# Another order of the row pairs in attention, with the row transfers on ScalarE's queue

**Trace summary.** The page is one execution under the profiler, slowest core; times in us unless marked ns, Lnnn a source line. Parts: engine busy times, 40 slices in busy tenths (PEclk is TensorE's granted clock), DMA queues, the critical chain, the costliest instruction groups (busy, mean ns, idle before and its releaser), DMA issues. The chain is left out here.

```text
span 1488.0 us, 17349 instructions
## 1 busy us (share of the span) xinstructions
PE 1340.4 (90%) x6320; PEld 622.9 (42%) x6320; DVE 854.5 (57%) x1247; ACT 543.2 (37%) x528; POOL 783.4 (53%) x670
## 2 busy tenths in 40 slices
PE   4899987889998987999999988889989999889997
PEld 2344443344444433444454534434444443334443
DVE  5454656766765446577633255678766554654552
ACT  4413244343344332445420232534333443233331
POOL 5426456256666552677650355655555565444543
PEclk9999998999999999999999998989999999989998
DMA  7986635455566799899659574343566787986542
GB/s 186 215 213 234 198 102 163 128 165 154 163 181 163 184 215 241 236 221 235 168 121 206 186 238 150 102 144 101 152 182 193 204 220 180 229 207 151 148 128 71
DMA packets 385333, 263.30 MB, mean 177 GB/s; under 512 B 310976, under 2 KB 343488, under 8 KB 382944
## 3 DMA queue, kind: packets, MB, share of 16 engines
q1 hardware_dynamic: 366112, 237.81, 61.9%
q10 hardware_dynamic: 19136, 24.38, 5.1%
HBM read 127.40 MB, written 59.77 MB: 126 GB/s over the span
## 5 line engine op out<-in xcount | busy, mean ns | idle before, releaser
L541 PE MATMUL ring<-region,rings 128*128 128x512 f16 x1920 | 431.1, 384 | 26.9 <-DMA rings<-rings 22.1
L541 PE MATMUL ring<-xh,rings 128*128 128x512 f16 x1536 | 356.8, 391 | 45.5 <-DMA rings<-rings 37.3
L541 PE MATMUL ring<-region 128*128 128x512 f16 (+3 forms) x1920 | 372.8, 357 | 26.3 <-DMA region<-xh 26.2
L541 PEld LDWEIGHTS ring<-region,rings 128*128 128x128 f16 x1920 | 189.0, 99 | 261.7 <-issue 32.7
L541 PEld LDWEIGHTS ring<-region 128*128 128x128 f16 x1920 | 185.2, 101 | 209.3 <-issue 35.9
L541 PEld LDWEIGHTS ring<-xh,rings 128*128 128x128 f16 x1536 | 153.0, 101 | 234.4 <-issue 59.4
L810 DVE TENSOR_TENSOR rings<-temps,rings 128x1024 f16<-128x1024 f32 x80 | 150.8, 1886 | 81.8 <-ACT rings L1054 81.8
L541 PE MATMUL ring<-even,rings 128*128 128x512 f16 x768 | 175.9, 387 | 11.3 <-DVE xio L841 11.3
L841 DVE SCALAR_TENSOR_TENSOR xio<-ring,coef,xio 128x512 f32<-128x512 f32 x164 | 118.0, 746 | 88.8 <-PE ring L541 85.5
L1181 POOL TENSOR_SCALAR veps<-mv 128x1 f32<-128x1 f32 x128 | 55.0, 430 | 209.4 <-DVE mv L691 207.4
L1054 ACT ACTIVATE rings<-temps 128x1024 f16<-128x1024 f32 x80 | 83.8, 1051 | 140.6 <-POOL temps L1245 87.6
(11 more groups left out here) (100 smaller groups left out, 1246.0 us busy)
## 6 DMA issues: line engine op xcount, KB each, us to landing
xio<-in_L_attn_x SPq DMA_DIRECT2D x48, 1024.0 KB, 6.0
xio<-in_L_attn_x SPq DMA_DIRECT2D x32, 512.0 KB, 4.6
x_rows<-xio SPq DMA_DIRECT2D x16, 1024.0 KB, 6.0
region<-x_rows SPq DMA_DIRECT2D x32, 512.0 KB, 4.7
out_x<-region SPq DMA_DIRECT2D x32, 512.0 KB, 5.4
energies<-xio SPq DMA_DIRECT2D x56, 256.0 KB, 3.8
rings<-in_L_ffn_weight SPq DMA_DIRECT2D x16, 512.0 KB, 5.6
weights<-rings SPq DMA_DIRECT2D x16, 512.0 KB, 6.6
```

The source lines that it names most:

```text
L541: mm = nc.tensor.matmul(ps, lhs[u], rhs[v], start=first and n == 0, stop=last and n == 2, skip_group_check=onto)
```

**Starting point.**

| | before |
|---|---|
| median of 3 runs | 1486.68 us (1478.9 to 1486.74) |
| profiled execution, time / span | 1489.81 / 1488.0 us |
| PE busy | 1340.4 us (90%) |
| DVE / ACT / POOL busy | 57% / 37% / 53% |
| mean granted TensorE clock | 0.96 of full speed |
| turns of the left operands | 144 of them on SyncE's queue, 4.3 us median to landing |

**Task.**

```python
x = L0_attn_x                                   # (2, 2048, 1024) f32
a = layernorm(x)
energy = einsum('bit,bjt->bij', a, a)           # symmetric
attention = softmax(max(energy) - energy)
x = x + layernorm(gamma * einsum('bij,bjt->bit', attention, a) + a)
f = layernorm(x)
y = f @ weight.T + bias + lora                  # lora: rank 16, adapter by batch
x = x + layernorm(y)
```

**Modification.** The pair handled at place m is SEQ[m], in the order 0, 1, 7, 6, 5, 4, 3, 2. The pair without later columns (7) now comes third, and the last one (2) has later columns, whose sums the VectorE takes in a new function. The x1 rows are stored by place, so the feed-forward follows the same order and only the output addresses are mapped. Three transfers of each pair (the accumulator rows, the residual rows, the x1 store) move from SyncE's queue to ScalarE's; the residual load goes from step 6 of its pair to step 1 of the next.

```diff
+    SEQ = (0, 1, 7, 6, 5, 4, 3, 2)
+    MORE = [sum(1 for q in range(p + 1) if SEQ[q] < NP - 1) for p in range(NP)]
+    TILE = [2 * SEQ[i // 2] + i % 2 for i in range(NT)]
...
-                sp.dma_start(out_tiles[b * NT + i], y[:, i % 2, :]).then_inc(out_dma[i % 2], DMA)
+                sp.dma_start(out_tiles[b * NT + TILE[i]], y[:, i % 2, :]).then_inc(out_dma[i % 2], DMA)
...
-                load_acc(b, 0)
...
-                            turn_left(h + 2, m + (s >= 5))
+                            turn_left(h + 2, SEQ[m + (s >= 5)])
...
-                        if s == 4:
-                            if m:
-                                store_x1(b, m - 1)
-                            if m + 1 < NP:
-                                load_acc(b, m + 1)
-                        if s == 6:
-                            load_res(b, m)
...
-                    lhs = [left_t[:, h % 3, 2 * n + u, :] if n <= m else left[:, h % 3, n, u, :] for u in range(2)]
+                    lhs = [left_t[:, h % 3, 2 * n + u, :] if n <= SEQ[m] else left[:, h % 3, n, u, :] for u in range(2)]
...
+            def sum_below(b, m):
+
+                q = SEQ[m]
+                if q == NP - 1:
+                    return
+                dve.wait_ge(exp_done, 2 * (b * NP + m) + 2)
+                if b or m:
+                    dve.wait_ge(one_t, b * (NP - 1) + MORE[m] - 1)
+                for r in range(2):
+                    nc.vector.tensor_reduce(cs[:, r, :], strip[m % 2][:, r, 2 * q + 2:NT, :].rearrange("p j n -> p n j"), AX.X, ALU.add)\
+                      .then_inc(cs_done, 1)
...
+                        if s == 5 and m == NP - 2:
+                            sum_below(b, NP - 1)
...
+            def load_acc(b, m):
+                if m < 2:
+                    act.wait_ge(rl_done, 3 * (b * NP + NP - 1 + m))
+                else:
+                    act.wait_ge(x1_done, b * NT + 2 * (m - 1))
+                act.dma_start(acc[:, m % 2, :, :], x_pairs[b * NP + SEQ[m]]).then_inc(acc_dma[m % 2], DMA)
+
+            def load_res(b, m):
+                if m:
+                    act.wait_ge(x1_dma, DMA * (b * NP + m))
+                else:
+                    wait_energies(act, b, NE - 1)
+                act.dma_start(x_res[:, :, :], x_pairs[b * NP + SEQ[m]]).then_inc(res_dma, DMA)
+
+            def store_x1(b, m):
+                act.wait_ge(x1_done, b * NT + 2 * m + 2)
+                act.dma_start(x1d[b * NP + m], x_res[:, :, :]).then_inc(x1_dma, DMA)
...
-                        if m == 0 and s == 1:
-                            norm_acc(b, 0)
+                        if m == 0 and s == 0:
+                            load_acc(b, 0)
+                        if s == (0 if m else 1):
+                            norm_acc(b, m)
+                        if s == 1 and m:
+                            load_res(b, m - 1)
...
-                        if s == 6 and m + 1 < NP:
-                            norm_acc(b, m + 1)
+                        if s == 5:
+                            if m:
+                                store_x1(b, m - 1)
+                            if m + 1 < NP:
+                                load_acc(b, m + 1)
...
+                        load_res(b, NP - 1)
+                    if i == 2:
+                        store_x1(b, NP - 1)
```

More of the change, by code:

```diff
@@ L294, in n @@
             def n(q):
-                return 4 if q < NP - 1 else 2
+                return 4 if SEQ[q] < NP - 1 else 2
             return DMA * sum(n(q) for a in range(b + 1) for q in range(m % 2, NP, 2) if a < b or q <= m)
@@ L369, in load_strip @@
                     free_strip(b, m - 2)
-                wait_energies(sp, b, COLUMN[m // 2 + 1] - 1)
+                q = SEQ[m]
+                wait_energies(sp, b, COLUMN[q // 2 + 1] - 1)
                 s = strip[m % 2]
                 for r in range(2):
[L373 to L376, removed]
+                    n = 2 * q + 1 + r
+                    sp.dma_start(s[:, r, 0:n, :].rearrange("p j n -> p (j n)"), ed[b, 2 * q + r, :, 0:n * P]).then_inc(s_dma[m % 2], DMA)
+                    if q < NP - 1:
+                        sp.dma_start(s[:, r, 2 * q + 2:NT, :], ed[b, 2 * q + 2:NT, :, (2 * q + r) * P:(2 * q + r + 1) * P]
                                      .rearrange("j p n -> p j n")).then_inc(s_dma[m % 2], DMA)
@@ L505, in _ @@
                 for i in range(NT):
-                    if i == 2:
-                        store_x1(b, NP - 1)
                     if i < NT - 4:
@@ L576, in transpose_minima @@
             def transpose_minima(b, m):
-                s = strip[m % 2]
+                s, q = strip[m % 2], SEQ[m]
                 pe.wait_ge(s_dma[m % 2], strip_loads(b, m))
@@ L583, in transpose_minima @@
                     pe.wait_ge(weff_done, 2 * NK * (b + 1))
-                tr = nc.tensor.transpose(ps_min[:, 0:P], s[:, 1, 2 * m, :], ident[:, :])
-                if m < NP - 1:
-                    pe.wait_ge(cm_done, b * (NP - 1) + m + 1)
+                tr = nc.tensor.transpose(ps_min[:, 0:P], s[:, 1, 2 * q, :], ident[:, :])
+                if q < NP - 1:
+                    pe.wait_ge(cm_done, b * (NP - 1) + MORE[m])
                     for r in range(2):
@@ L591, in spread_minima @@
             def spread_minima(b, m):
-                if m == NP - 1:
+                q = SEQ[m]
+                if q == NP - 1:
                     return
@@ L595, in spread_minima @@
                 if m:
-                    pe.wait_ge(diff_done, b * (NP - 1) + m)
+                    pe.wait_ge(diff_done, b * (NP - 1) + MORE[m] - 1)
                 else:
@@ L600, in spread_minima @@
                     tr = nc.tensor.transpose(ps_min[:, BANK + r * P:BANK + (r + 1) * P],
-                                             rmin[:, 2 * m + r:2 * m + r + 1].to_broadcast([P, P]), ident[:, :])
+                                             rmin[:, 2 * q + r:2 * q + r + 1].to_broadcast([P, P]), ident[:, :])
                 tr.then_inc(sp_t, 1)
             def sum_columns(b, m):
-                if m == NP - 1:
+                if SEQ[m] == NP - 1:
                     return
-                pe.wait_ge(cs_done, 2 * (b * (NP - 1) + m + 1))
+                pe.wait_ge(cs_done, 2 * (b * (NP - 1) + MORE[m]))
                 if b or m:
@@ L773, in column_minima @@
                 for r in range(2):
-                    ins = nc.vector.tensor_reduce(cm[:, r, :], strip[m % 2][:, r, 2 * m + 2:NT, :].rearrange("p j n -> p n j"), AX.X, ALU.min)
+                    ins = nc.vector.tensor_reduce(cm[:, r, :], strip[m % 2][:, r, 2 * q + 2:NT, :].rearrange("p j n -> p n j"), AX.X, ALU.min)
                 ins.then_inc(cm_done, 1)
             def row_minima(b, m):
-                s, g = strip[m % 2], b * NP + m
+                s, q, g = strip[m % 2], SEQ[m], b * NP + m
@@ L779, in row_minima @@
                 dve.wait_ge(cm_t, g + 1)
[L780 to L783, removed]
+                nc.vector.tensor_scalar(s[:, 0, 2 * q + 1, :], ps_min[:, 0:P], 1.0, None, ALU.mult, ALU.min,
+                                        accum_out=mins[:, 2 * q, 4:5]).then_inc(et_done, 1)
@@ L784, in row_minima @@
+                if q < NP - 1:
+                    nc.vector.tensor_reduce(mins[:, 2 * q:2 * q + 2, 5], ps_min[:, P:3 * P].rearrange("p (r n) -> p r n", r=2), AX.X, ALU.min)\
                       .then_inc(cmr_done, 1)
-                    dve.wait_ge(cmr_done, b * (NP - 1) + m + 1)
+                    dve.wait_ge(cmr_done, b * (NP - 1) + MORE[m])
                 dve.wait_ge(et_done, g + 1)
-                dve.wait_ge(ev_done, number["E", b, COLUMN[m // 2 + 1] - 1] + 1)
-                nc.vector.tensor_reduce(rmin[:, 2 * m:2 * m + 2], mins[:, 2 * m:2 * m + 2, :], AX.X, ALU.min).then_inc(rmin_done, 1)
+                dve.wait_ge(ev_done, number["E", b, COLUMN[q // 2 + 1] - 1] + 1)
@@ L789, in row_minima @@
+                nc.vector.tensor_reduce(rmin[:, 2 * q:2 * q + 2], mins[:, 2 * q:2 * q + 2, :], AX.X, ALU.min).then_inc(rmin_done, 1)
                 dve.wait_ge(rmin_done, g + 1)
-                nc.vector.tensor_scalar(ebias[:, 2 * m:2 * m + 2], rmin[:, 2 * m:2 * m + 2], 1.0 / (XS * XS), LN14, ALU.mult, ALU.add)\
+                nc.vector.tensor_scalar(ebias[:, 2 * q:2 * q + 2], rmin[:, 2 * q:2 * q + 2], 1.0 / (XS * XS), LN14, ALU.mult, ALU.add)\
                   .then_inc(eb_done, 1)
             def less_minima(b, m):
-                if m == NP - 1:
+                q = SEQ[m]
@@ L795, in less_minima @@
+                if q == NP - 1:
                     return
-                dve.wait_ge(sp_t, b * (NP - 1) + m + 1)
-                n = NT - 2 * m - 2
+                dve.wait_ge(sp_t, b * (NP - 1) + MORE[m])
+                n = NT - 2 * q - 2
                 for r in range(2):
-                    rows = strip[m % 2][:, r, 2 * m + 2:NT, :]
+                    rows = strip[m % 2][:, r, 2 * q + 2:NT, :]
```

(39 more changed lines are left out.)

**Outcome.** The kernel now needs 3.9% more time.

| | before | after |
|---|---|---|
| median | 1485.94 us (4 runs) | 1543.22 us (4 runs, 1538.25 to 1546.33) |
| ratio, 95% interval | | 1.0393 (1.035 to 1.0437) |
| profiled span | 1488.0 us | 1540.0 us |
| PE busy | 1340.4 us | 1347.4 us |
| mean granted TensorE clock | 0.962 | 0.944 |

A forecast was written before the change was run, and what follows sets the result against it. TensorE, busy 90% of the span, sets the time; its idle time can be won. Per batch 10 less 3 plus 2 gives 9 us, 18 us for two: 1486.7 to 1469 us, range 1452 to 1486.

The forecast's parts named there:

- SyncE's queue no longer holds row transfers between turns: back about 2 us: Row transfers leaving SyncE's queue, together with the residual load leaving the strip load's moment, give back about 2 us a batch.
- The gain of the order: End of attention: smaller turns for the last two pairs remove half to two thirds of 18.3 us, some 10 a batch.
- The price of large turns under strip loads: Third to fifth pair: turns of 16, 14 and 12 blocks cost 1 us each more, about 3 us a batch.
- The residual load away from the strip load: Residual load moves from step 6 to the next pair's step 1; with SyncE's freed queue, back about 2 us.
- The added work on VectorE and ScalarE: Two column sums for the last pair and 48 transfer issues on ScalarE were said to lie off TensorE's path.
- The way to the other side that I named: Turns under strip loads come 3 us later in four pairs of both batches, about 1499 us; slower had chance 0.13.

**Why the prediction was wrong.**

The main cause of the slowdown is the queue of two transfers, not the order of the pairs. In every pair the x1 store and the load of the accumulator rows, 1 MB each, were moved from SyncE's queue, where they stood behind the DMA transpose (the turn) for the pair's last product, to ScalarE's queue, where they run beside it. I forecast 1469 us, and it took 1543. TensorE's waits for turned operands grew from 59.3 to 102.5 us; they are 107.7 us with the queues of the change alone and 61.1 with the order alone. With the queues of the change and the old order the kernel took 1540 us, with the new order and the old queues 1488 us, beside 1485 us for the kernel before; with only these two transfers put back it took 1471 us, beside 1480.

- **The step that failed** was "SyncE's queue no longer holds row transfers between turns: back about 2 us" a batch. I counted the transfers' place in that queue as a cost to the turns behind them. It was a protection for the turn ahead of them. The DMA engines were busy anyway (300 GB/s at a share of 1.19 before, 330 at 1.10 with the queues alone changed). With the rows on a second queue, the two queues got about the same number of packets through, 196 for the turn and 212 for the rows in 3 us, but the turn's hold some 250 bytes and the rows' some 4.7 KB. So the turn moved 0.05 of 1.04 MB: the same 6-block turn landed 10.8 us after its issue instead of 5.4, and TensorE waited 6.9 us for it instead of 1.5. The changed kernel has five such waits a batch, ten in all, which sum to 79.6 us.
- The Trainium skill states in "DMA: Bandwidth & Descriptors", section "Rules for kernel authors", that spreading DMAs over the issuing engines doesn't help bandwidth, as all run on the same 16 DMA engines and interleave. The two rates above agree with it; what it costs the turn is from the runs.
- **That it is the running side by side**, not the rows' lateness, is shown by one wait more: with the rows held on ScalarE's queue until the turn has landed, the loss fell from 3.9% to 1.2%. What makes the 1.2% wasn't tested, and the trace of that kernel, from a run at 1483.5 us where the median is 1493.0, shows no added wait for turns (54.1 us). Nor was it tested which of the two transfers, store or load, costs more.
- **The gain of the order, "some 10 us a batch" of 18.3 us at the end of attention, was over-sized.** With the order alone these waits fell in the first batch from 18.3 to 15.3 us; in the second, which held only 13.5 us before, they came to 14.1. The full DMA slices of the profile's page had made me take the whole sum for DMA volume. But in the first batch 6.6 us before the first feed-forward product and 2.2 us for the weights are no waits for these turns, and they stayed (7.4 and 2.5 us). What sets the first feed-forward product was not isolated.
- **The price of large turns under strip loads, "about 3 us a batch", was somewhat small.** With the order alone it was 5.8 us in the first batch (17.9 to 23.7 us) and 2.3 in the second (13.7 to 16.0), 8.1 us against the 6 forecast. So the order comes out at 1.0027 (1.0 to 1.0055), no gain, where the prediction's terms for it gave 14 us less.
- **The residual load away from the strip load** was rightly seen as a gain, as far as the runs show. With the new order, moving it to ScalarE's queue and to step 1 of the next pair, with the normalisation of the accumulator rows one step later, gave 0.9946 of the time before (0.9912 to 0.998), against 1.0027 (1.0 to 1.0055) without. That is 0.8%, some 12 us, and which of the three moves brings it was not tested. The two ratios come from two chips, each beside its own runs of the kernel before; their intervals do not overlap. So the change holds a gain of half a per cent, covered by the loss of the two other transfers.
- **The added work on VectorE and ScalarE** costs little, as said: VectorE is busy 864.2 us against 854.5, and waits on the row minima are 17.6 against 15.2 us.
- **The way to the other side that I named**, turns of 16 to 12 blocks late under the strip loads, 1499 us, had the right place but the wrong reason, their size, and forecast a loss of 12 us where 57 were measured. With the turns cut back to their old sizes (a kernel for timing only) it still took 1545 us.

**What to carry to other kernels.**

In this kernel the order of a queue worked as a priority. A bulk transfer issued behind an urgent one on the same queue left it alone; on another queue it took bandwidth from it, even where it was issued 2.3 us later. What counts is also the size of the packets: beside a transfer with large ones, a turn in packets of 250 bytes got a twentieth of the bytes. Before a transfer is moved to a free queue, look at what is in flight at that moment and who waits for it; move it to a quiet step first, and hold it behind the urgent transfer's completion if it must stay. A stretch whose DMA share is full also held waits that aren't DMA volume: price each by its own row.

**What the runs showed of the hardware that I had not expected.**

- Two transfers on two queues shared the DMA engines by the packet, not by the byte: 229 packets each in 3 us, with 0.06 and 0.96 MB.
- The changed kernel's first five 16-block turns (512 KB), issued from 323.3 to 345.7 us, landed in 4.3 to 4.7 us. The sixth, beside a 2 MB strip load and 2 MB of rows, took 22.0 us. From 357 to 366 us the DMA engines' share was 1.41, 1.41 and 0.88 in three windows of 3 us, but they moved only 83, 71 and 70 GB/s, where 300 to 330 GB/s were seen elsewhere:

```profile
357.00:360.00 3.00, 0.28 (x2) 0.00 (x0) 2.27 (x4) 1.06 (x1) 0.00 (x0) 1.00 1.41 83
360.00:363.00 3.00, 0.00 (x0) 0.00 (x0) 0.00 (x0) 0.00 (x0) 0.00 (x0) 0.71 1.41 71
363.00:366.00 3.00, 0.00 (x0) 0.00 (x0) 0.00 (x0) 0.00 (x0) 0.00 (x0) 0.50 0.88 70
```

  Of these 9 us queue 1, the turn's, had 965 packets with 0.25 MB at a share of 82.9%. That is about 124 ns a packet, where it was 19 ns with that queue alone at work (1065 packets in 1 us at a share of 127.7%). So the 16.20 us wait holds more than the sharing by packets. Why the packets become so slow there stays open.
- The issue of a transpose itself can take long: 1.5 us at the median in the changed kernel, 9.0 and 12.1 us for the two that were issued at 351.3 and 360.3 us, and 12.4 us for the longest, against 6.6 us in the kernel before. The second of the two could be issued only when the first was through, 9.0 us after it.
